# A graph-attention kernel in which VectorE takes the next head's maxima, the normalization and the ELU results earlier in its order

**Profile.** How to read it: one execution, slowest core, us unless ns; L and a number is a source line. 1 busy time by engine, 2 the same in 40 slices (tenths; PEclk the granted TensorE clock), 3 DMA queues, 4 the chain that set the end, 5 groups by cost and what they waited for, 6 DMA issues and landing times. The chain is left out here.

```text
span 1186.5 us, 17506 instructions
## 1 busy us (share of the span) xinstructions
PE 1114.7 (94%) x7124; PEld 1045.2 (88%) x7124; DVE 836.6 (71%) x1390; ACT 513.0 (43%) x1052; POOL 30.4 (3%) x40
## 2 busy tenths in 40 slices
PE   5999999999999999999999999739999899999998
PEld 5878886789989998999999999729999899889998
DVE  7998896899768886788768778679856623341263
ACT  4232322375547654556547654155445613431120
POOL 4200001020000000000000000000000000000000
PEclk9999999989999999999999999969999999999999
DMA  6133130021011100201020100013002300000321
GB/s 221 66 113 116 40 122 18 1 63 54 1 51 40 54 1 1 89 16 40 1 69 22 54 1 1 1 56 115 28 27 68 116 1 1 27 14 1 131 75 56
DMA packets 27618, 58.44 MB, mean 49 GB/s; under 512 B 3492, under 2 KB 6152, under 8 KB 27536
## 3 DMA queue, kind: packets, MB, share of 16 engines
q1 hardware_dynamic: 27344, 56.96, 14.5%
q10 hardware_dynamic: 192, 0.32, 0.1%
HBM read 41.73 MB, written 15.54 MB: 48 GB/s over the span
## 5 line engine op out<-in xcount | busy, mean ns | idle before, releaser
L1330 PE MATMUL banks<-hs,ring_hi 128*128 128x258 f32 (+1 forms) x1600 | 299.4, 288 | 2.8 <-DVE z L997 2.8
L1330 PEld LDWEIGHTS banks<-hs,ring_hi 128*128 128x128 f32 (+1 forms) x1600 | 247.9, 188 | 4.2 <-DVE z L997 3.0
L1330 PE MATMUL banks<-hs,ring_lo 128*128 128x258 f32 (+1 forms) x800 | 227.0, 284 | 0.0
L248 ACT ACTIVATE e<-banks,al 128x256 f32<-128x256 f32 (+1 forms) x500 | 193.9, 491 | 22.4 <-PE banks L233 22.4
L1330 PEld LDWEIGHTS banks<-hs,ring_lo 128*128 128x128 f32 (+1 forms) x800 | 150.9, 189 | 0.0
L256 ACT ACTIVATE ring_hi<-pf 128x512 fp32r<-128x512 f32 (+1 forms) x125 | 81.6, 653 | 159.8 <-DVE pf L267 156.6
L1358 PE MATMUL banks<-w_hi,oT_hi 128*128 128x384 f32 (+1 forms) x320 | 109.5, 342 | 12.7 <-DVE rows L1025 6.9
L265 DVE TENSOR_TENSOR e<-e 128x512 f32<-128x512 f32 (+1 forms) x125 | 84.5, 676 | 36.6 <-ACT e L248 36.4
L1358 PE MATMUL banks<-w_lo,oT_hi 128*128 128x384 f32 (+1 forms) x320 | 109.0, 341 | 0.0
L1358 PE MATMUL banks<-w_hi,oT_lo 128*128 128x384 f32 (+1 forms) x320 | 108.9, 340 | 0.0
L1204 PE MATMUL banks<-w_hi,xT_hi 128*128 128x512 f32 x240 | 97.4, 406 | 0.5 <-DVE w_lo L781 0.5
(11 more groups left out here) (262 smaller groups left out, 2109.7 us busy)
## 6 DMA issues: line engine op xcount, KB each, us to landing
h_scratch<-stage SPq DMA_DIRECT2D x30, 256.0 KB, 2.0
hs<-h_scratch SPq DMA_DIRECT2D x30, 256.0 KB, 2.9
w_st<-in_L_gnn_W SPq DMA_DIRECT2D x4, 1536.0 KB, 7.4
w_st<-in_L_gnn_W SPq DMA_DIRECT2D x16, 384.0 KB, 3.5
gw_st<-in_L_gnn_W SPq DMA_DIRECT2D x12, 384.0 KB, 3.8
xr<-in_x SPq DMA_DIRECT2D x9, 384.0 KB, 10.1
rows<-in_x SPq DMA_DIRECT2D x9, 384.0 KB, 3.2
x_scratch<-rows SPq DMA_DIRECT2D x9, 384.0 KB
```

What stands on the lines that cost most here:

```text
L248: last = nc.scalar.activation(self.e[:, local % 2, a, i, 0:n], self.p_shift[:, a, 0:n], ACT.Exp, bias=scores[a][:, g * G + i:g * G + i + 1])
L1330: last = nc.tensor.matmul(p_a[0:m, dt, half, 0:HH], wt.ring[a][:, s // G, s % G, dt * P:dt * P + m], hs[:, s, b, half * HH:(half + 1) * HH ...
```

**Timings so far.**

| what | value |
|---|---|
| median of 3 runs | 1191.17 us (1186.42 to 1191.92) |
| profiled execution | 1188.23 us, span 1186.5 us |
| granted TensorE clock, mean | 0.986 |
| PE busy (share of the span) | 1114.7 us (94%) |
| DVE busy | 836.6 us (71%) |
| ACT busy | 513.0 us (43%) |
| PE busy, 340 to 785 us of the span | 414.36 of 445 us |
| DVE busy, same stretch | 343.09 us |
| ACT busy, same stretch | 235.06 us |

**Computes.**

```python
h = jnp.maximum(_layernorm(x), 0.0)
# _gat_layer(x, src, dst, W, a_src, a_dst, bias, concat)
h = (x @ W).reshape(N, H, C)
al_s = jnp.einsum('nhc,hc->nh', h, a_src)
al_d = jnp.einsum('nhc,hc->nh', h, a_dst)
e = jax.nn.leaky_relu(al_s[src] + al_d[dst], NEG_SLOPE)
m = jax.ops.segment_max(e, dst, num_segments=N)
ex = jnp.exp(e - m[dst])
denom = jax.ops.segment_sum(ex, dst, num_segments=N)
out = jax.ops.segment_sum(h[src] * (ex / denom[dst])[:, :, None], dst, num_segments=N)
# _L0_gnn_ref
h = jax.nn.elu(_gat_layer(x, src, dst, W1, att_src1, att_dst1, b1, concat=True))
out = _gat_layer(h, src, dst, W2, att_src2, att_dst2, b2, concat=False)
```

**Patch.** In a head's fifth chunk the maxima are taken behind the weights of groups 0 and 1 (before: at groups 1 and 2, behind the low parts), with TensorE's second batch of transposes at source tile 4 (before 7) and the transpose of the shift at tile 7 (before 9). In a head's first chunk, from head 1 on, the normalization and the first addition stand ahead of group 3's weights, and the second addition behind that group. In every chunk the ELU results stand ahead of the W2 split and of group 4's weights (before: behind them and group 3's low part). No instruction is added or left out.

```diff
                     for g in range(NG - 1):
+                        if g == NG - 2 and c == 0 and h >= 1:
+                            normalize(last)
+                            add_products(second_last, range(1))
                         wt.weigh(nc, dve, counts, q, c, g)
+                        if c == NC - 1 and not final and g <= 1:
+                            take_peaks(h, g)
                         if second_last is not None and g == 0:
                             elu_lo(second_last, 0)
...
                         if c == 0 and 1 <= g <= 2:
                             split_rows(h, g - 1)
-                        if c == NC - 1 and not final and g >= 1:
-                            (lambda: take_peaks(h, 0), lambda: take_peaks(h, 1), lambda: keep_shift(h))[g - 1]()
-                    if last is not None:
-                        normalize(last)
-                    if second_last is not None:
-                        add_products(second_last, range(2))
+                        if c == NC - 1 and not final and g == NG - 2:
+                            keep_shift(h)
+                    if c == 0 and h >= 1:
+                        add_products(second_last, range(1, 2))
+                    else:
+                        if last is not None:
+                            normalize(last)
+                        if second_last is not None:
+                            add_products(second_last, range(2))
...
                     if c == 0:
                         split_rows(h, 3)
+                    if last is not None:
+                        elu_out(last)
                     if c == 1:
                         split_weights(h, range(2))
                     wt.weigh(nc, dve, counts, q, c, NG - 1)
                     wt.lo(nc, dve, q, c, NG - 2)
-                    if last is not None:
-                        elu_out(last)
                     wt.lo(nc, dve, q, c, NG - 1)
...
-                if s == 7:
+                if s == 4:
                     pe.wait_ge(reduced, 3 * h + 3)
                     for t in range(8, T):
                         last = nc.tensor.transpose(p_g[0][:, (t - 8) * P:(t - 7) * P], top[:, t * P:(t + 1) * P], ident[:, :])
                     last.then_inc(top_t, 1)
-                if s == 9:
+                if s == 7:
                     turn_shift(h + 1, p_g[1][0:4 * T, 0:P])
```

**Predicted.** TensorE was taken to set the first layer's end, idling where VectorE works late. Savings of 3.5 + 3 + 4.2 + 3.7 made 14 us, less 2 for waits returning elsewhere: 1179 us predicted, range 1172 to 1188.

**Outcome.** Run time stayed within half a per cent, down by 0.48%.

| | before | with the change |
|---|---|---|
| median | 1188.78 us (20 runs) | 1183.77 us (20 runs) |
| lowest to highest | 1186.15 to 1193.9 us | 1180.6 to 1189.18 us |
| profiled execution, span | 1188.23 us, 1186.5 us | 1186.09 us, 1184.3 us |
| granted TensorE clock, profiled execution | 0.986 | 0.978 |
| PE busy, DVE busy | 1114.7, 836.6 us | 1119.0, 839.4 us |

The ratio is 0.9952, with a 95% interval from 0.994 to 0.9963: 5.0 us faster. The time lies in the forecast range, but the gain is well under half of the 12 us that were forecast, and at 0.48% it falls in the outcome that had been given a chance of 0.17 (within 0.5%), not 0.77.

The account below looks back on a forecast made before the run.

Parts of the forecast that it names:

- The waits that bound the kernel: First layer: TensorE sets the end; each head leaves it four short idle stretches ended by late VectorE work, 17.7 us in 490.
- The maxima and the shift: Fifth chunk: maxima run where VectorE was idle, saving 3.5 us; the shift's copy is ready earlier, saving 3 us of "issue" wait.
- comes after less work: Shift's copy: readiness moves from 466.1 to about 463.7 us, TensorE arrives 1.2 us earlier, some 0.5 us per head stay.
- The normalization at a head's start: First chunk: normalization and first sum ahead of the fourth group keep 1.4 of 1.8 us, over three heads 4.2 us.
- The earlier ELU result saves its 2.7 us, and about 1 more in head 0: ELU results moved earlier remove TensorE's waits for them, 2.7 us, plus about 1 us in head 0 as an estimate: 3.7.
- for waits that come back elsewhere: 2 us taken off the summed saving of 14 us for waits reappearing at other, unnamed places.
- The rival: ELU results delay the last group's weights in most of 19 chunks: up to 23 us lost, about 1200 us; held unlikely.

**Why the prediction was right in its direction and too large in its gain.**

**The main cause.** The change is faster by 5.0 us (1188.78 to 1183.77 us) because two of its three parts together save about 11.4 us and the third takes about 6 us back. With the ELU results at their old place and the other two parts kept, the kernel took 1178.95 us, 0.9904 of the kernel before; with the ELU results alone moved it took 1194.94 us, 1.0041 of it. Forecast were 12 us. The time lies in the stated range because that range went up to 1188 us; the likeliest outcome named, faster by over 0.5%, was missed by a hair (0.48%).

**The waits that bound the kernel.** The prediction held that TensorE sets the end and that each head leaves it short idle stretches that VectorE's order causes. Right: the waits for the maxima (3.5 us) and the three waits for the first product's bank at the heads' starts (5.5 of 6.9 us) went down to short gaps, and the time followed.

**The maxima and the shift.** Forecast: 3.5 us, and 3 us of the 4.6 us wait under "issue" in front of the products, 6.5 in all. Moved alone they gave 0.9946 of the kernel before, or 6.4 us, within 0.9923 to 0.997. The trace shows less: 3.5 us and 1.3 us. TensorE came to the products 1.1 us earlier in its chunk, as forecast (1.2), but the copy of the shift that it waits for ended only 1.5 us earlier (18.9 us behind the start of the chunk's weighted sums, 20.4 before), where 2.4 was forecast. So 1.1 us a head stayed and not 0.5. The reason given, that the copy "comes after less work", does not hold: in both kernels it stands in VectorE's list behind the weights of group 3, with the same maxima ahead of it.

**The normalization at a head's start.** Forecast: 1.4 of 1.8 us in each of three heads, 4.2 us. Right, with its remainder: from the "issue" wait to the wait for the ELU result in the next head's second chunk TensorE took 67.6 us with the maxima alone moved (398.92 - 331.34) and 66.2 us with the normalization moved too (397.80 - 331.65). What is left are the two additions, behind whose ends (494.30 and 496.70 us) TensorE's products start at 494.36 and 496.75 us. By the times the part is worth about 5 us, known to a few microseconds.

**The step that failed** is "The earlier ELU result saves its 2.7 us, and about 1 more in head 0". It priced a wait by its length and did not ask what ends the next one. In a head's second chunk the first transposes of the ELU results waited 1.1 to 1.4 us for `z`, and the second transposes up to 0.5 us for their bank. That bank is emptied by way of the W2 chain: VectorE's low parts of two blocks, the loads of two more blocks (3.6 to 4.2 us), their high parts on ScalarE, the next exponentials, the high and the low part of the transposed ELU results. The first wait was hidden under that chain. Taken away, it came back whole at the second transposes: 1.7 us in heads 1 and 2 in one profile of the change, 2.0 and 2.1 us in the other. In head 0 it was 4.6 us: the 1.1 and 0.5 us of before, 1.3 us by which the ELU result's 1.22 us pushed the chain itself back, and 1.7 us that TensorE had lost before to a lower clock ahead of that wait and did not lose now. The 2 us taken off "for waits that come back elsewhere" were of the right kind, but no place was named for them, and the term came out some 10 us lower than its 3.7. Two runs show the chain. With the second half of the W2 split moved out of the second chunk, and the ELU results left early, the waits there went and the kernel took 1179.0 us beside 1185.18 us for the change. With the ELU results put back in the second chunks alone, four of nineteen, it took 1177.73 us, 0.989 of the kernel before.

**The clock** was not in the forecast. In head 0 the pause of 4.6 us was followed by a window at 0.50, the lower of TensorE's two levels, and that took the kernel from 0.3 us ahead to 2.4 us behind. The kernel before had a stretch at 0.50 in that chunk as well (263 to 266 us), but ahead of the wait for `z`, which hid it: where it did not come, that wait was 2.65 us in place of 1.1, and the first transposes started 9.4 us behind the first weighted sum all the same (271.12 - 261.69, against 271.10 - 261.66). Behind the last wait of the chunk nothing hides it. Among the 20 runs of the change the mean granted clock went from 0.976 to 0.986 and the time from 1189.18 to 1180.6 us. The Trainium skill, "TensorE: Matmul & The Clock Gate", section "Part 1: The HAM clock gate (the "warmup" mystery)", says that the engine's default state is the throttled one and that activity releases it, and that the count of slow matmuls differs between runs of one kernel. With the second of these this case's traces agree: pauses in the same places, of 2.0 and 2.1 us in one execution of the change and 1.7 and 1.8 us in another, were followed by a lower clock in the first and not in the second.

**The rival** that was named, the last group's weights coming late in most chunks, did not happen: TensorE has no wait for them in any of these chunks, and the kernel with the ELU results early everywhere but in the second chunks was as fast as the one with all of them put back. The order did cost, but by the W2 split behind the ELU result and not by the weights.

**What stays open**: why one pause lowers the clock and another as long does not. Pauses of 1.93 and 1.96 us had none behind them in the kernel with the ELU results alone moved; of three of 1.84 us in the kernel before, one had (0.79 from 496 to 500 us). How much of the 6.2 us between the change and the kernel without the early ELU results is the clock was read from traces, not isolated. In one pair of profiles the loss was 3.1 us in head 0, the chain's 1.3 us and the lower clock together, and 1.5 us behind the last chunk's pause; in the other profile of the change a lower clock in heads 1 and 2 cost 1.8 us more in each.

**What to carry to other kernels.**

A short wait is worth its length only if the next wait on the same engine isn't ended by a chain that started before it: follow the releaser of the next wait back across the engines, here to a load of weights, before adding the removed wait to the sum. Where an engine works in order, what is moved up delays all that it passes; ask which of these starts a transfer, since here 1.2 us of work ahead of a buffer's release delayed everything behind the transfer by 1.3 us. Before you count on work coming earlier, check that its place in its engine's list has really moved. And two waits merged into one longer pause can cost more than their sum, because TensorE's clock may drop behind it, where no later wait hides the slow stretch.

**What the runs showed of the hardware.**

A pause of 4.6 us of TensorE between busy stretches was followed in both profiles of the change by a stretch at the lower clock, 0.50 from 276 to 282 us in the first. Pauses of 1.7 to 2.1 us sometimes had one behind them and sometimes not. One such stretch made a head 1.8 us longer, 129.8 us in place of 128.0 in two executions of one kernel. Where a wait for another engine followed it, it cost nothing: 9.4 us to the end of that wait with such a stretch and without.

Behind the release of its staging buffer a block of W2, 384 KB, was loaded and ScalarE could start on it 3.6 to 4.2 us later.
